# Attention probabilities times values as three fp32r products of rounded parts and remainders

**Profile.** One profiled execution on the slowest core, in us unless ns is written; L12 is line 12 of the kernel. 1 busy time (PEld: TensorE's weight loads), 2 busy tenths in 40 slices (PEclk: granted clock), 3 DMA queues, 4 the chain that ended last, 5 costly groups with the idle time before them and its releaser, 6 DMA issues.

```text
span 1127.8 us, 15323 instructions
## 1 busy us (share of the span) xinstructions
PE 940.0 (83%) x5062; PEld 742.8 (66%) x5062; DVE 765.6 (68%) x2145; ACT 491.5 (44%) x1060; POOL 336.6 (30%) x358
## 2 busy tenths in 40 slices
PE   1828763738799999899989987979999999999994
PEld 1526532525589999766566655769999856666664
DVE  4476749576778989766366715769898966456623
ACT  2436573426544555533434235535554543333330
POOL 1525550325656766400000002137676500000000
PEclk9968876868989999899999998989999989999998
DMA  6000000000000000042232220000000032223223
GB/s 209 1 0 1 1 1 0 1 0 1 0 1 1 1 1 1 3 143 70 72 96 85 71 72 1 1 1 2 1 1 2 1 119 82 67 85 97 71 72 94
DMA packets 27326, 43.06 MB, mean 38 GB/s; under 512 B 4976, under 2 KB 9072, under 8 KB 26992
## 3 DMA queue, kind: packets, MB, share of 16 engines
q1 hardware_dynamic: 27248, 42.09, 11.9%
HBM read 39.45 MB, written 2.62 MB: 37 GB/s over the span
## 4 chain that ended last, share of the span: by engine, by line
PE 70%; DVE 16%; issue 7%; ACT 5%; POOL 1%; DMA 0%; DVEq 0%; ACTq 0%
PE PS L729 22%; PE PS L847 11%; PE PS L820 10%; PE PS L784 3%; PE PS L808 2%; PE PS L809 2%; PE PS L624 2%; PE PS L711 2%; PE PS L654 2%; DVE X L1666 2%; PE PS L829 1%; PE PS L575 1%; DVE xn L1347 1%; PE PS L580 1%; PE PS L639 1%
## 5 line engine op out<-in xcount | busy, mean ns | idle before, releaser
L1121 ACT ACTIVATE prod<-PS,gate_s 128x192 f32<-128x192 f32 x384 | 140.5, 418 | 124.9 <-PE PS L729 120.4
L1590 DVE SCALAR_TENSOR_TENSOR acc<-PS,gate_s,acc 128x192 f32<-128x192 f32 x512 | 188.0, 406 | 7.1 <-PE PS L729 5.5
L729 PE MATMUL PS<-wqkv_h,xt_h 128*128 128x384 f32 x512 | 181.3, 354 | 2.1 <-ACT prod L1121 2.0
L729 PE MATMUL PS<-wqkv_l,xt_h 128*128 128x384 f32 x512 | 174.0, 340 | 0.0
L729 PE MATMUL PS<-wqkv_h,xt_l 128*128 128x384 f32 x512 | 174.0, 340 | 0.0
L1162 ACT ACTIVATE p_t<-PS 128x512 f32<-128x512 f32 (+3 forms) x160 | 83.7, 531 | 184.2 <-PE PS L811 110.7
L847 PEld LDWEIGHTS PS<-late,mx_s 128*128 128x128 f32 x1024 | 131.5, 195 | 49.0 <-issue 23.5
L847 PE MATMUL PS<-late,mx_s 128*128 128x128 f32 x1024 | 139.1, 282 | 20.9 <-DVE mx_s L1658 14.3
L820 PE MATMUL PS<-p_t,qkv 128*65 128x512 f32 (+3 forms) x320 | 143.6, 534 | 0.0
L1626 DVE TENSOR_REDUCE row_max<-PS 128x1 f32<-128x512 f32 (+3 forms) x160 | 93.4, 608 | 52.7 <-PE PS L784 36.1
L729 PEld LDWEIGHTS PS<-wqkv_h,xt_h 128*128 128x128 f32 x512 | 97.3, 190 | 11.8 <-DVE acc L1590 3.7
(11 more groups left out here) (241 smaller groups left out, 1689.7 us busy)
## 6 DMA issues: line engine op xcount, KB each, us to landing
mx_s<-spread SPq DMA_DIRECT2D x256, 128.0 KB, 2.9
out_dram<-X SPq DMA_DIRECT2D x1, 2048.0 KB, 8.7
raw<-wqkv_dram SPq DMA_DIRECT2D x1, 1536.0 KB, 6.3
late<-late_dram SPq DMA_DIRECT2D x1, 1024.5 KB, 8.5
early<-early_dram SPq DMA_DIRECT2D x1, 745.5 KB, 4.2
spread<-rw_t SPq DMA_DIRECT2D x16, 32.0 KB, 1.6
raw<-split_dram SPq DMA_DIRECT2D x1, 384.0 KB, 8.6
w_gx<-w_in_dram SPq DMA_DIRECT2D x8, 1.0 KB, 2.0
```

The lines of the kernel that those rows point to most:

```text
L729: last = nc.tensor.matmul(bank(4 + g % RING)[:, 0:2 * QKV], x_part[:, par, tok], w_part[:, cols], start=(m == 0), stop=(m == 2))
L1121: nc.scalar.activation(prod[:, t % 2, 2 * m + h, :], bank(4 + g % RING)[:, h * QKV:(h + 1) * QKV], ACT.Copy, scale=gate_s[:, par, t, e:e + ...
L1590: last = v.scalar_tensor_tensor(acc[:, q, h, :], y, weight, acc[:, q, h, :], ALU.mult, ALU.add)
```

**Timings so far.**

| what | value |
|---|---|
| median of three runs | 1129.75 us (1128.2 to 1137.13) |
| profiled execution | 1129.84 us, span 1127.8 us |
| busy PE | 940.0 us, 83% |
| busy PEld (weight load) | 742.8 us, 66% |
| busy DVE | 765.6 us, 68% |
| busy ACT | 491.5 us, 44% |
| busy POOL | 336.6 us, 30% |
| chain that ended last | PE 70%, DVE 16%, issue 7%, ACT 5%, POOL 1% |

**Reference program.**

```python
# x: (2, 2048, 128); 16 experts, head dimension 64; all fp32
rw = gating(hidden)                                   # (b, t, 16), softmax over the chosen experts
q = einsum('bte,bted->btd', rw, einsum('btc,ecd->bted', hidden, q_proj))   # k and v alike
scores = einsum('bqd,bkd->bqk', q, k) / 8
scores = where(causal, scores, -inf)
attn = einsum('bqk,bkd->bqd', softmax(scores), v)
mixed = attn[:, :, None, :] * rw[..., None]
out = einsum('bted,edc->btc', mixed, o_proj)
x = x + 0.5 * out
```

**Change tried.** The exponentials are rounded to fp32r into a ring `p_h` of five buffers, taken a second time in fp32 into `p_t` (now two buffers), and GpSimd writes the difference of the two into `p_l` (four buffers). The values are split the same way, once for each chunk, into `v_h` (with the ones) and `v_l`, on GpSimd between its sums of the projection. The value product of a tile becomes three fp32r products into the same bank: v_h by p_h, v_l by p_h, v_h by p_l. It now stands three tiles behind the scores; the estimated cost of `pv` in the schedule, and the places of `bc` and `og`, are changed too. `rw_t` becomes a part of `sum_s`.

```diff
--- before.py
+++ after.py
@@ -42,7 +42,7 @@
 RING = 4
 
 SIDE = 2 + HD
-VONE = QKV + 2
+VONE = HD + 2
 
 PER_ROW = T // CHUNK
 PAIRS = 2
@@ -86,10 +86,10 @@
     return REP[s] * CHUNKS, REP[s] * TILES
 
 
-PE_COST = {"prep": 0.9, "low": 0.0, "max": 0.23, "nm": 0.22, "st": 0.46, "pv": 0.86, "sum": 0.9, "rw": 0.9, "bc": 0.0, "og": 0.87}
-PV_LAG = 2
-BC_AHEAD = 2
-OUT_FROM = 1.1
+PE_COST = {"prep": 0.9, "low": 0.0, "max": 0.23, "nm": 0.22, "st": 0.46, "pv": 0.69, "sum": 0.9, "rw": 0.9, "bc": 0.0, "og": 0.87}
+PV_LAG = 3
+OUT_FROM = 2.6
+BC_AHEAD = 2.4
 PREP_AT = 1.2
 PREP_ROW_END = 12.7
 LOW_FROM = 3.9
@@ -119,11 +119,13 @@
 
 def outputs(c):
 
-    events = []
-    for g in range(E // 2 + BC_AHEAD):
-        events += [("bc", c, g)] if g < E // 2 else []
-        events += [("og", c, g - BC_AHEAD)] if g >= BC_AHEAD else []
+    events = [("og", c, g) for g in range(E // 2)]
     return events[:-2] + [("sum", c, 0)] + events[-2:]
+
+
+def with_spreads(placed):
+
+    return placed + [(at - BC_AHEAD, ("bc", *e[1:])) for at, e in placed if e[0] == "og"]
 
 
 def maxima(c):
@@ -141,7 +143,7 @@
         main, out, late = attention(c), outputs(c - 1) if c else [], [] if last else maxima(c + 1)
         total = sum(PE_COST[e[0]] for e in main + out + late) + 2.0
         row_end = (c + 1) % PER_ROW == 0
-        placed = spaced(main, 0.0, total) + spaced(out, OUT_FROM, total) + [(0.0, ("rw", c, 0))]
+        placed = spaced(main, 0.0, total) + with_spreads(spaced(out, OUT_FROM, total)) + [(0.0, ("rw", c, 0))]
         if not last:
             after_prep = PREP_ROW_END if row_end else PREP_AT
             start = after_prep + MAX_FROM if c else 0.0
@@ -149,7 +151,8 @@
             placed += spaced(late, start, end) + [(max(total - NM_FROM, end), ("nm", c + 1, 0))]
             placed += [] if c == 0 else [(after_prep, ("prep", c + 1, 0)), (after_prep + LOW_FROM, ("low", c + 1, 0))]
         order += [e for _, e in sorted(placed, key=lambda p: p[0])]
-    order += outputs(CHUNKS - 1)
+    last = with_spreads(spaced(outputs(CHUNKS - 1), 0.0, 10.0))
+    order += [e for _, e in sorted(last, key=lambda p: p[0])]
     for c in range(CHUNKS):
         at = order.index(("og", c, E // 2 - 1)) + (ADD_LATER if c + 1 < CHUNKS else 1)
         order.insert(at, ("add", c, 0))
@@ -186,7 +189,9 @@
     return SHARED[n] if n >= 0 else (None, 0, 0)
 
 
-PT_RING = 4
+PT_RING = 2
+HI_RING = 5
+LO_RING = 4
 PARTS = 4
 ATT = 3
 SLOTS = 8
@@ -327,20 +332,24 @@
         xt_l = sb("xt_l", [P, 2, CHUNK], F32R)
         acc = sb("acc", [P, 2, 2, QKV])
         prod = sb("prod", [P, 2, PROD, QKV])
-        qkv = sb("qkv", [P, TILES, VONE])
+        qkv = sb("qkv", [P, TILES, QKV])
+        v_h = sb("v_h", [P, TILES, VONE], F32R)
+        v_l = sb("v_l", [P, TILES, HD], F32R)
         q_two = sb("q_two", [P, 2, CHUNK], F32R)
         q_max = sb("q_max", [HD + CT, 2, CHUNK], F32R)
         k_two = sb("k_two", [P, T], F32R)
         k_one = sb("k_one", [HD + CT, T], F32R)
         p_t = sb("p_t", [P, PT_RING, CHUNK])
+        p_h = sb("p_h", [P, HI_RING, CHUNK], F32R)
+        p_l = sb("p_l", [P, LO_RING, CHUNK], F32R)
         row_max = sb("row_max", [P, 2, CT, PER_ROW])
         top = sb("top", [P, CT])
         neg_max = sb("neg_max", [P, 2, CT])
         inv_sum = sb("inv_sum", [P, 2, CT])
         sum_s = sb("sum_s", [HD + 1, 2, CHUNK])
+        rw_t = sum_s[0:E, :, :]
         att_t = sb("att_t", [P, 2, CHUNK])
         mx_s = sb("mx_s", [P, SLOTS, CHUNK])
-        rw_t = sb("rw_t", [E, 2, CHUNK])
         wqkv_f, split_f = raw[:, 0:E * QKV], raw[:, E * QKV:]
         wt |= {name: split_f[lo:hi, at:at + n] for name, (pack, lo, hi, at, n) in PLACES.items() if pack == "split"}
         wt["win2"] = wt["win2"].rearrange("p (j r) -> p j r", j=OC)
@@ -480,7 +489,7 @@
                     normalised(s, par, par)
 
                 pool.wait_ge(sem("xn_ready", s), after(C0 + 1))
-                for tile, value in ((k_one[HD:HD + CT, :].bitcast(F32), 1.0), (qkv[:, :, QKV:VONE], 1.0)):
+                for tile, value in ((k_one[HD:HD + CT, :].bitcast(F32), 1.0), (v_h[:, :, HD:VONE].bitcast(F32), 1.0)):
                     own.did(nc.gpsimd.memset(tile, value))
                     own.settle()
 
@@ -497,17 +506,43 @@
                     nc.gpsimd.tensor_tensor(qkv[:, bass.ds(n, 1), 0:QKV].rearrange("p o d -> p (o d)"), prod[:, q, 2, :], prod[:, q, 3, :],
                                             ALU.add).then_inc(sem("qkv_done", s), 1)
 
+                def split(c):
+
+                    tiles = slice(CT * c, CT * (c + 1))
+                    pool.wait_ge(sem("qkv_done", s), after(N0 + CT * (c + 1) - 1))
+                    own.did(nc.gpsimd.tensor_copy(v_h[:, tiles, 0:HD], qkv[:, tiles, 2 * HD:QKV]))
+                    own.settle()
+                    nc.gpsimd.tensor_tensor(v_l[:, tiles, :], qkv[:, tiles, 2 * HD:QKV], v_h[:, tiles, 0:HD].bitcast(F32),
+                                            ALU.subtract).then_inc(sem("v_split", s), 1)
+
                 def chunk(c, par, ahead):
                     for t in range(CT):
                         gather(c, par, t)
                         if ahead and t == 1:
                             normalised(s, c + 2, par)
+                        if c and t == 1:
+                            split(c - 1)
 
                 for i in range(0, CHUNKS // 2 - 1):
                     for par in range(2):
                         chunk(2 * i + par, par, True)
                 for par in range(2):
                     chunk(CHUNKS - 2 + par, par, False)
+                split(CHUNKS - 1)
+
+                def remainder(c, k):
+
+                    n = nth(s, ("st", c, k))
+                    pool.wait_ge(sem("exp_done", s), n)
+                    if n > LO_RING:
+                        pool.wait_ge(sem("pv_done", s), n - LO_RING)
+                    cols = slice(max(k - CT * (c % PER_ROW), 0) * P, CHUNK)
+                    nc.gpsimd.tensor_tensor(p_l[:, PLACE["st", c, k] % LO_RING, cols], p_t[:, PLACE["st", c, k] % PT_RING, cols],
+                                            p_h[:, PLACE["st", c, k] % HI_RING, cols].bitcast(F32), ALU.subtract).then_inc(sem("p_low", s), 1)
+
+                for kind, c, k in ORDER:
+                    if kind == "st":
+                        remainder(c, k)
 
             def heads(s):
 
@@ -813,12 +848,17 @@
 
                 def values(c, k):
 
-                    pe.wait_ge(sem("exp_done", s), nth(s, ("st", c, k)))
+                    pe.wait_ge(sem("p_low", s), nth(s, ("st", c, k)))
+                    if k % CT == 0:
+                        pe.wait_ge(sem("v_split", s), C0 + PER_ROW * (c // PER_ROW) + k // CT + 1)
                     if k == 0 and C0 + c:
                         pe.wait_ge(sem("att_ready", s), ATT * (C0 + c))
                     cols = slice(max(k - CT * (c % PER_ROW), 0) * P, CHUNK)
-                    nc.tensor.matmul(bank(4)[0:HD + 1, cols], qkv[:, ROW_TILES * (c // PER_ROW) + k, 2 * HD:QKV + 1],
-                                     p_t[:, PLACE["pv", c, k] % PT_RING, cols], start=(k == 0), stop=(k == key_tiles(c) - 1),
+                    tile = ROW_TILES * (c // PER_ROW) + k
+                    high, low = p_h[:, PLACE["st", c, k] % HI_RING, cols], p_l[:, PLACE["st", c, k] % LO_RING, cols]
+                    nc.tensor.matmul(bank(4)[0:HD + 1, cols], v_h[:, tile, 0:HD + 1], high, start=(k == 0), stop=False, skip_group_check=True)
+                    nc.tensor.matmul(bank(4)[0:HD, cols], v_l[:, tile, :], high, start=False, stop=False, skip_group_check=True)
+                    nc.tensor.matmul(bank(4)[0:HD + 1, cols], v_h[:, tile, 0:HD + 1], low, start=False, stop=(k == key_tiles(c) - 1),
                                      skip_group_check=True).then_inc(sem("pv_done", s), 1)
 
                 def sums(c, n):
@@ -1156,9 +1196,12 @@
                 def probabilities(c, k):
 
                     act.wait_ge(sem("st_done", s), nth(s, ("st", c, k)))
+                    if nth(s, ("st", c, k)) > HI_RING:
+                        act.wait_ge(sem("pv_done", s), nth(s, ("st", c, k)) - HI_RING)
+                    cols = slice(max(k - CT * (c % PER_ROW), 0) * P, CHUNK)
+                    nc.scalar.activation(p_h[:, PLACE["st", c, k] % HI_RING, cols], bank(6 + PLACE["st", c, k] % 2)[:, cols], ACT.Exp, scale=HD ** -0.5)
                     if nth(s, ("st", c, k)) > PT_RING:
-                        act.wait_ge(sem("pv_done", s), nth(s, ("st", c, k)) - PT_RING)
-                    cols = slice(max(k - CT * (c % PER_ROW), 0) * P, CHUNK)
+                        act.wait_ge(sem("p_low", s), nth(s, ("st", c, k)) - PT_RING)
                     nc.scalar.activation(p_t[:, PLACE["st", c, k] % PT_RING, cols], bank(6 + PLACE["st", c, k] % 2)[:, cols], ACT.Exp,
                                          scale=HD ** -0.5).then_inc(sem("exp_done", s), 1)
```

**Forecast.** The prediction took TensorE to bound the attention stages and summed -21 us (cheaper product), +13 (chunk ends) and -7 (later output products) to -15 us: 1115 us, range 1098 to 1131.

**Effect.** Run time went up by 0.77%.

| | before | after |
|---|---|---|
| median, 17 runs each | 1130.34 us | 1139.64 us |
| ratio after / before | | 1.0077, 95% interval 1.0061 to 1.0094 |
| span of the profiled execution | 1127.8 us | 1140.3 us |

What follows compares the result with a forecast made beforehand.

Steps and rivals of the forecast that it cites:

- TensorE bounds the attention stages: In the two attention stages TensorE was taken as the bound, busy for 187 of 200 and 193 of 207 us.
- The product gets cheaper by 21 us: Value products: three fp32r products about 0.75 us a tile against 0.90, 24 us in all, taken as 21 for diagonal pieces.
- 0.15 us of tail: Value product of a tile: 0.15 us held in the old 0.90 us, added to about 0.60 us for three products.
- The new order gives 7 us: Both attention stages: later output products take back most of TensorE's 7.2 us a stage waiting for DVE, 7 us over both.
- GpSimd's subtraction fits beside a tile: Attention stages: a 1.3 us subtraction, some 175 us over both, fits in 2.5 us a tile, 1.8 in densest chunks.
- The ends of chunks lose 0.8 us each, 13 us in all: At 16 chunk ends, a later last value product and exponentials at half rate behind the result's copies lose 13 us.
- The way to the other side: At all 16 chunk starts the 2.5 us chain is exposed; 40 - 21 gives 1149 us; slower was given 0.14.

**Why the prediction was wrong.**

The forecast was 1115 us, and 1139.64 us were measured. The main cause is the second exponential. Without it, and with all else of the change kept, the kernel took 1109.94 us instead of 1139.64, 2.7% less, and 1.9% less than the kernel before. ScalarE is in no sense full over a stage (busy for 108 of 219 us). But behind a chunk's last value product its queue holds three copies of the result, the next chunk's exponentials, the copy of the gate weights and, in some chunks, four copies for the chunk after. With two exponentials a tile it ran for 10 us without a gap in the chunk whose timeline was read (from 509.25 us), and TensorE, which has two banks for scores and gets each back only after the second exponential, waits 13.3 us in a stage for them (4.5 us with one exponential). Behind some of these waits its clock was halved for 3.4 us, and the same matmuls took longer.

The ledger of the change. Each row adds one part to the kernel of the row above it; the ratios are to the kernel before, and the last column is the step between two ratios times 1130.3 us:

| step | ratio to before | adds |
|---|---|---|
| the new order, fp32 product | 0.9960 | -4.5 us |
| three fp32r products, one exponential, no subtraction | 0.9788 | -19.4 us |
| GpSimd's subtraction | 0.9806 | +2.0 us, within the intervals |
| second exponential (the changed kernel) | 1.0077 | +30.6 us |

Point by point:

- TensorE bounds the attention stages: right for the most part, as it is still busy for 196 of 219 us. It was wrong at the starts of chunks, where TensorE waits for ScalarE.
- The product gets cheaper by 21 us: right, 19.4 us by the ratios and 18.1 us by TensorE's busy time in two kernels of the same order. An fp32 product shows as two records and was 0.90 us a tile; the three fp32r ones save 0.113 us of it, where 0.13 (21 us over 160 tiles) was reckoned. The 0.15 us of tail in that reckoning was read off no row; no run shows it by itself. The Trainium skill, "FP8 and Floating Point Precision", TensorE Precision Notes, has true fp32 as four passes through the array, high and low parts of both operands. The change does three of these products itself and leaves out the smallest. An estimate from that page is that one pass in four is saved, a quarter at most. The measured 18.1 us are 13% of the 143.6 us that the fp32 products were busy, so they stay under it; what the rest of that time is no run shows.
- The new order gives 7 us, called most of a wait of 7.2 us a stage: right in kind, over-sized, though 7 us are only half of the 14.4 us of both stages. The wait for DVE's products with the weights went from 7.2 to 0.9 us a stage, but 5.0 us for the exponential came in its place, and 4.5 us were gained.
- GpSimd's subtraction fits beside a tile: right in the main. In the kernel with one exponential it costs 2 us, which the measurement can't tell from none. Beside the second exponential it costs 5 us (without it the ratio to the kernel before was 1.0032 instead of 1.0077).
- The ends of chunks lose 0.8 us each, 13 us in all: this is the step that failed. The mechanism was named, the result's copies ahead of exponentials that pass at half the rate, but the term is 31 to 33 us (30.6 with the second exponential alone put back, 32.7 with the subtraction too), 2 us for each of the 16 chunks in the mean. The first stage's chunks grew by 0.2 to 4.4 us each over the kernel with one exponential. The 0.8 us were never read off ScalarE's queue. Its timeline at a chunk's start, in the kernel before, shows breaks of 1.27 and 0.58 us, 1.85 us in all, within its first 9 us. With the new order and one exponential a single break of 0.34 us is left there, so of the 2.5 us of five second exponentials 2.1 us had no room, and TensorE stood waiting. To show that the added work fits, the forecast compared means, 1.2 us of ScalarE with 2.5 us of stage a tile (1.8 us in the densest chunks), and a mean hides this.
- What the prediction had not at all: the clock. Its average over the first attention stage fell from 0.98 to 0.95. Against the kernel with one exponential the stage was 15.6 us longer, 9.7 us of it in TensorE's idle time (23.4 against 13.7) and 5.9 us in TensorE's busy time for the same matmuls (195.7 against 189.8). Matmuls put ahead of the waits, with no use for the result, brought the kernel from 1139.64 to 1132.99 us and three half-clock stretches of 3.4 us back to the full clock. That run ties 6.6 us to the clock; the share of the rest of the 11.8 us (twice 5.9) was not tested by itself.

The way to the other side that the prediction gave (chain of two exponentials and the subtraction exposed at every chunk's start, 1149 us) was nearer to the truth in size. Its third link was small: with the subtraction taken out TensorE still waited 13.3 us for the exponential, and the kernel gained 5 us.

Open: whether some order keeps the gain. Moving the next chunk's preparation later cut the wait for the exponential to 7.8 us, but packed the row maxima so closely that TensorE waited 7.7 us for DVE. TensorE's idle time in the stage stayed the same (23.8 against 23.4 us), its busy time for the same matmuls rose from 195.7 to 200.3 us as the clock fell from 0.95 to 0.93, and the kernel took 1151.45 us. A third bank for scores wasn't tried.

**What to carry to other kernels.**

Before moving work to an engine that is busy for half of a stage, read its timeline at the stage's densest place, the start of a chunk or a tile row, and count what its queue holds there against the breaks in it, as the new order will leave them (here 0.34 us, where the old order had 1.85); the share of busy time over the stage answers another question. Ask which buffer the added work holds: here the scores' bank stayed taken for a second exponential, and with two banks this stops TensorE. And a wait of one or two microseconds on TensorE can cost more than itself, as its clock may be halved behind it.

**What the runs showed of the hardware.**

- In the changed kernel the granted clock fell to half for 3.4 us right behind a wait of 1.87 us (clock halved from 517.8 us, the wait ended at 516.9). It fell again, from 548.5 us, behind three waits of 0.9, 0.7 and 1.2 us that ended at 544.1, 545.5 and 548.3 us, and so from 654.3 us in the same place of a later chunk. A wait of 1.85 us that ended at 624.5 us in the same execution had no such effect, as the window behind it shows:

```profile
544.10 0.50 PE L843 MATMUL PS<-q_two,k_two 128*128 128x512 f32 x1 [0.94 <-ACT p_t L1205]
...
545.50 0.50 PE L843 MATMUL PS<-q_two,k_two 128*128 128x512 f32 x1 [0.68 <-ACT p_t L1205]
...
624.54 0.50 PE L843 MATMUL PS<-q_two,k_two 128*128 128x512 f32 x1 [1.85 <-ACT p_t L1205]
```
```profile
624.00:630.00 6.00, 5.46 (x34) 4.56 (x34) 3.16 (x6) 3.64 (x7) 5.15 (x4) 1.00 0.20 64
```

  The Trainium skill, "TensorE: Matmul & The Clock Gate", Part 1, says that a monitor of TensorE's recent activity sets the array's clock to 1.2 or 2.4 GHz. The fillers agree: matmuls of no use kept the clock up. Why one wait had the effect and its twin had not stays open.
- A product of DVE with both inputs in SBUF took 694 ns at most while GpSimd was idle, and up to 1779 ns beside GpSimd's subtraction; the median hardly moved. This is the line of the product by its source, before and after:

```profile
L1658 DVE TENSOR_TENSOR mx_s<-mx_s,att_t x128: 672/683/694, 485.1 to 1110.0; 128x512 f32<-128x512 f32 x128
```
```profile
L1701 DVE TENSOR_TENSOR mx_s<-mx_s,att_t x128: 674/686/1779, 486.8 to 1123.3; 128x512 f32<-128x512 f32 x128
```

  With the subtraction taken out the longest is 694 ns again. The Trainium skill, "SBUF — State Buffer", "SBUF: two separate sides", says that a DVE instruction with two SBUF inputs and a GpSimd instruction that reads SBUF take turns on one pair of ports, for a whole instruction each. The trace agrees: most products are untouched, and some wait for about a whole subtraction (1.1 us longer, where one takes 1.28 us). The longest record on GpSimd's side is longer still. Its subtraction took 1276 ns in the median and 4145 ns at most, and at 548.3 us ScalarE and TensorE came out of a wait for one of those (the lines of the subtraction, and of the timeline, of the changed kernel):

```profile
L540 POOL TENSOR_TENSOR p_l<-p_t,p_h x160: 448/1276/4145, 476.3 to 1113.7; 128x512 fp32r<-128x512 f32 x112, 128x384 fp32r<-128x384 f32 x16, 128x256 fp32r<-128x256 f32 x16, 128x128 fp32r<-128x128 f32 x16
...
548.30 0.60 ACT L1205 ACTIVATE p_t<-PS 128x512 f32<-128x512 f32 x1 [2.37 <-POOL p_l L540]
...
548.32 0.57 PE L859 MATMUL PS<-p_h,v_h 128*65 128x512 f32 x1 [1.19 <-POOL p_l L540]
```

  The longer products of DVE cost next to nothing: with one exponential DVE was busy for 19 us more a stage than without the subtraction (136.0 against 116.9), and the kernel took 2 us longer, within the intervals.
